# Layer 1's attention: exponentials over two PSUM banks at a time, row maxima over one bank at a time

## The diff under test

The scores get four banks, as two places of two banks: one exponential now covers both heads of a chunk, 1024 columns, instead of one head's 512. The maxima keep three banks, as three places of one: one maximum covers one head's 401 keys instead of two heads' 802. The numbers of matmuls, of columns and of bytes stay as they are; there are 416 exponentials instead of 832 and 1024 maxima instead of 512. TensorE waits once for both heads' scores, and once for each head's maximum. `TURN_AFTER`, the number of maxima between a step's last one and the transpose of its maxima, stays 2 and so counts half as many columns.

```diff
-    SCORE, MAXS, ACC = 0, 3, 7
-    SCORE_PLACES, MAX_PLACES = 3, 2
+    SCORE, MAXS, ACC = 0, 4, 7
+    SCORE_PLACES, MAX_PLACES = 2, 3
...
-            for i, (t, blk) in enumerate([(t, blk) for t in range(TT) for blk in range(BLOCKS)]):
-                order.append(("max", k, t, blk))
+            for i, (t, blk, h) in enumerate([(t, blk, h) for t in range(TT) for blk in range(BLOCKS) for h in range(G0)]):
+                order.append(("max", k, t, blk, h))
...
-        first_turn, per_step = order.index(("turn", 0)), BLOCKS * TT + 1
+        first_turn, per_step = order.index(("turn", 0)), BLOCKS * TT * G0 + 1
...
-        return MAXS + 2 * (n % MAX_PLACES)
+        return MAXS + n % MAX_PLACES
...
-                    for i in range(n * SUB, (n + 1) * SUB):
-                        act.wait_ge(score_done, i + 1)
-                        act.wait_ge(prob_used, i + 1)
-                        nc.scalar.activation(prob[0:r, i % NP, :], psum[0:r, SCORE + i % SCORE_PLACES, :], ACT.Exp, scale=DK1 ** -0.5).then_inc(exp_done, 1)
+                    for i in range(n * CC, (n + 1) * CC):
+                        act.wait_ge(score_done, (i + 1) * G0)
+                        act.wait_ge(prob_used, (i + 1) * G0)
+                        at_i = i * G0 % NP
+                        bank = SCORE + i % SCORE_PLACES * G0
+                        nc.scalar.activation(prob[0:r, at_i:at_i + G0, :], psum[0:r, bank:bank + G0, :], ACT.Exp, scale=DK1 ** -0.5).then_inc(exp_done, 1)
...
-                    t, blk = use[2:]
-                    out = mx[k % 2][:, blk, :].rearrange("p (h t) -> p h t", h=G0)[:, :, t]
-                    V.tensor_reduce(out, psum[:, place(n):place(n) + G0, 0:MAX_BLOCK], AX.X, ALU.max).then_inc(max_free, 1)
-                    if (t, blk) == (TT - 1, BLOCKS - 1):
+                    t, blk, h = use[2:]
+                    V.tensor_reduce(mx[k % 2][:, blk, h * TT + t:h * TT + t + 1], psum[:, place(n), 0:MAX_BLOCK], AX.X, ALU.max).then_inc(max_free, 1)
+                    if (t, blk, h) == (TT - 1, BLOCKS - 1, G0 - 1):
...
-                    for h in range(G0):
-                        rows = rows_of(h)
-                        mm = T.matmul(psum[:, place(n) + h, 0:MAX_BLOCK], q2[g % BUFS][rows, q0:q0 + P], k2[g % BUFS][rows, k0:k0 + MAX_BLOCK],
-                                      start=True, stop=True)
+                    rows = rows_of(h)
+                    mm = T.matmul(psum[:, place(n), 0:MAX_BLOCK], q2[g % BUFS][rows, q0:q0 + P], k2[g % BUFS][rows, k0:k0 + MAX_BLOCK], start=True, stop=True)
                     mm.then_inc(max_done, 1)
...
+                pe.wait_ge(exp_done, n * CC + cc + 1)
                 for h in range(G0):
-                    i = n * SUB + cc * G0 + h
+                    bank = SCORE + (n * CC + cc) % SCORE_PLACES * G0 + h
...
-                    pe.wait_ge(exp_done, i + 1)
-                    T.matmul(psum[0:r, SCORE + i % SCORE_PLACES, :], k2[g % BUFS][rows, t * P:t * P + r], q2[g % BUFS][rows, q0:q0 + CHUNK],
+                    T.matmul(psum[0:r, bank, :], k2[g % BUFS][rows, t * P:t * P + r], q2[g % BUFS][rows, q0:q0 + CHUNK],
...
-                    pe.wait_ge(exp_done, SCORE_PLACES + (n + 1) * SUB)
+                    pe.wait_ge(exp_done, SCORE_PLACES + (n + 1) * CC)
```

More of the change, by code:

```diff
@@ L2284, in fill_place @@
                 else:
-                    t, blk = use[2:]
-                    if (cp, t, blk) == (0, 0, 0):
+                    t, blk, h = use[2:]
+                    if (cp, t, blk, h) == (0, 0, 0, 0):
                         pe.wait_ge(loaded[g % BUFS], (g // BUFS + 1) * LOADS)
```

## The computation

```python
def _L1_xattn_ref(x1, x2, wq, wk, wv, wo, bo):
    ...
    q = (x1 @ wq.T).reshape(b, n, HEADS, HEAD_DIM).transpose(0, 2, 1, 3)
    k = (x2 @ wk.T).reshape(b, m, HEADS, HEAD_DIM).transpose(0, 2, 1, 3)
    v = (x2 @ wv.T).reshape(b, m, HEADS, HEAD_DIM).transpose(0, 2, 1, 3)
    dots = jnp.einsum('bhnd,bhmd->bhnm', q, k) * SCALE
    attn = jax.nn.softmax(dots, axis=-1)
    out = jnp.einsum('bhnm,bhmd->bhnd', attn, v)
    out = out.transpose(0, 2, 1, 3).reshape(b, n, DIM)
    return out @ wo.T + bo
...
    x = x + _L1_xattn_ref(_layernorm(x, axis=-1), ctx_1024, L1_xattn_wq, L1_xattn_wk, L1_xattn_wv, L1_xattn_wo, L1_xattn_bo)
```

## Where the time went without the edit

| | us |
|---|---|
| median of 3 runs | 1695.79 (1693.58 to 1699.75) |
| the profiled execution, its own time | 1695.1 |
| its span in the trace | 1693.4 |
| TensorE busy (matmuls) | 1462.7 (86%) |
| VectorE busy | 1125.7 (66%) |
| ScalarE busy | 912.6 (54%) |
| exponentials, line 2218, 832 instructions | 444.9 |
| maxima, line 2256, 512 instructions | 470.3 |

### Its profile

The page is one execution under the profiler, slowest core; times in us unless marked ns, Lnnn a source line. Parts: engine busy times, 40 slices in busy tenths (PEclk is TensorE's granted clock), DMA queues, the critical chain, the costliest instruction groups (busy, mean ns, idle before and its releaser), DMA issues. The chain is left out here.

```text
span 1693.4 us, 30285 instructions
## 1 busy us (share of the span) xinstructions
PE 1462.7 (86%) x9952; PEld 719.6 (42%) x9955; DVE 1125.7 (66%) x2613; ACT 912.6 (54%) x1912; POOL 461.6 (27%) x402
## 2 busy tenths in 40 slices
PE   7886999999979369997564999999999998729998
PEld 3433444444448336664330233333333323517776
DVE  8615777777735546674777999999999990701111
ACT  4553777777721023332120799999999987202221
POOL 7532666656622523333410000000000000331111
PEclk9997999999989679999775899999999999859999
DMA  6444222228246111110622000000000001423441
GB/s 214 141 137 159 86 86 87 86 86 227 63 148 216 72 54 55 56 52 23 198 87 45 18 18 2 18 18 2 18 18 2 2 2 35 150 104 109 137 145 52
DMA packets 102889, 136.72 MB, mean 81 GB/s; under 512 B 16463, under 2 KB 82902, under 8 KB 102366
## 3 DMA queue, kind: packets, MB, share of 16 engines
q1 hardware_dynamic: 96350, 121.11, 23.0%
q0 software_dynamic: 6400, 13.83, 2.4%
HBM read 78.96 MB, written 60.47 MB: 82 GB/s over the span
## 5 line engine op out<-in xcount | busy, mean ns | idle before, releaser
L2218 ACT ACTIVATE prob<-psum 128x512 f32<-128x512 f32 (+1 forms) x832 | 444.9, 595 | 82.5 <-PE psum L2308 71.1
L2256 DVE TENSOR_REDUCE mx<-psum 128x2 f32<-128x802 f32 x512 | 470.3, 987 | 21.6 <-PE psum L2292 20.6
L2322 PE MATMUL psum<-prob,big 128*32 128x256 f32 (+1 forms) x3328 | 265.9, 392 | 4.6 <-ACT accs L2212 4.6
L900 POOL TENSOR_SCALAR attention_room<-attention_room 128x416 f32<-128x416 f32 x128 | 200.2, 1564 | 172.5 <-DVE attention_room L934 172.4
L2292 PE MATMUL psum<-k,q 48*128 48x401 f16 x1024 | 183.7, 354 | 31.2 <-DVE mx L2256 15.5
L943 DVE CUSTOM_DVE_ANT_0 mask_area<-psum,mask_area 128x416 f32<-128x416 f32 x256 | 140.6, 587 | 51.5 <-PE psum L983 51.5
L910 ACT ACTIVATE attention_room<-mask_area,attention_room 128x416 f32<-128x416 f32 x256 | 162.1, 636 | 22.0 <-DVE attention_room L943 22.0
L2308 PE MATMUL psum<-q,k 49*128 49x512 f16 (+1 forms) x832 | 166.9, 386 | 0.0
L2402 POOL IOTA x_and_y<- 128x16 f32 x1 | 0.2, 162 | 557.8 <-POOLq L2181 557.8
L968 PE MATMUL psum<-mask_area,attention_room 128*64 128x512 f32 (+1 forms) x512 | 137.4, 616 | 1.0 <-DVE big L928 1.0
L919 ACT COPY mask_area<-psum 128x512 f32<-128x512 f32 (+1 forms) x128 | 95.4, 746 | 68.5 <-PE psum L1000 61.9
(11 more groups left out here) (271 smaller groups left out, 2099.3 us busy)
## 6 DMA issues: line engine op xcount, KB each, us to landing
xbuf_d<-zeros SPq DMA_DIRECT2D x8, 2064.0 KB, 10.5
big<-in_w SPq DMA_DIRECT2D x16, 1024.0 KB, 9.4
w<-in_w SPq DMA_DIRECT2D x2, 4096.0 KB, 23.5
xbuf_d<-zeros SPq DMA_DIRECT2D x1, 6168.0 KB, 29.8
rows<-xbuf_d SPq DMA_DIRECT2D x8, 771.0 KB, 4.8
rows<-xbuf_d SPq DMA_DIRECT2D x40, 129.0 KB, 2.1
qh_d<-high SPq DMA_DIRECT2D x32, 128.0 KB, 1.8
ql_d<-low SPq DMA_DIRECT2D x32, 128.0 KB, 1.9
```

The lines of the kernel that those rows point to most:

```text
L900: nc.gpsimd.tensor_scalar(prob[u % TLAG][:, 0, :], prob[u % TLAG][:, 0, :], recip[:, u % TLAG, 0:1], None, ALU.mult).then_inc(pool_scaled, 1)
L2218: nc.scalar.activation(prob[0:r, i % NP, :], psum[0:r, SCORE + i % SCORE_PLACES, :], ACT.Exp, scale=DK1 ** -0.5).then_inc(exp_done, 1)
L2256: V.tensor_reduce(out, psum[:, place(n):place(n) + G0, 0:MAX_BLOCK], AX.X, ALU.max).then_inc(max_free, 1)
L2322: mm = T.matmul(psum[s * VW:(s + 1) * VW, ACC, cols], vS[0:r, t, h * VW:(h + 1) * VW], prob[0:r, (n * SUB + s) % NP, cols], start=(t == 0 ...
```

## On the chip

The edit cost 1.7% of the run time.

The changed kernel takes 1724.12 us (median of 4 runs, 1722.23 to 1726.86) against 1695.12 us for the kernel before beside it; the ratio is 1.0168, with a 95% interval of 1.0153 to 1.0184. By that ratio it is slower by about 28.5 us; forecast were 40 us, with a range that began at 1724 us. The profiled execution took 1723.08 us, its span 1721.3.

A forecast was written before the change was run, and what follows sets the result against it. VectorE was taken to bound layer 1's attention: 1695.8 us + 42 (maxima cut) - 2.3 (last step's exponentials) + 1 (gaps and TensorE) = 1736 us, range 1724 to 1752, with a 0.90 chance of slower.

The forecast's parts named there:

- VectorE sets the pace: Layer 1's attention, steady stretch: VectorE busy 29.37 of 30.00 us, ScalarE 27.53; TensorE's 29.53 held to be much interleaved waiting.
- The cost of the cut: Layer 1's row maxima, all 16 steps: two one-bank maxima take 0.998 us instead of 0.916; 512 pairs, +42 us.
- The exponentials off the path: Layer 1's exponentials: cheaper but mostly hidden; only the last step, without maxima and paced by ScalarE, gains: -2.3 us.
- TensorE and the small gaps: Layer 1's attention: finer places may remove small VectorE gaps, separately awaited matmuls load TensorE more; together +1 us.
- The way to the other side: Layer 1's maxima: one-bank maximum costs half a two-bank one, 0.458 us; time about 1686 us; chance of faster 0.05.

## Review

### Why the prediction was right in its direction and too high in its size

The main cause is the one that it named: in layer 1's attention VectorE sets the pace, and cutting each row maximum over two banks (802 columns) into two over one bank (401) adds 512 instructions to it. Where VectorE does not wait, a pair takes 0.964 us from start to start instead of 0.900. The 32 pairs of a step thus cost 2.05 us more; 0.34 us of it come back, as VectorE waits less, and a step takes 32.69 us instead of 30.98. With only the maxima cut, and matmuls, places and exponentials left as they were, the kernel took 1725.2 us (ratio 1.0176, interval 1.0159 to 1.0193), as slow as with the whole change (1724.12 us, 1.0168, interval 1.0153 to 1.0184).

- **VectorE sets the pace: right.** It was busy for 29.37 of 30.00 us before and 29.67 after. Its lead was thin, though, and the prediction had set TensorE's 29.53 us aside as in good part waiting: with half of the columns of each maximum left unread, the step of the kernel before fell only from 30.98 to 30.06 us.
- **The cost of the cut, forecast as 42 us: right in kind, over a quarter too large.** This is the main term that failed. The forecast for a pair was a fixed 153 ns for the added instruction, less 71 ns in which it overlaps its neighbour. The duration of one maximum of 401 columns was well foreseen: 570 ns, and 567 was measured. The miss is in the overlap. The prediction divided the 14.65 us of 16 maxima inside a step by 16, which counts the last one's tail, and the starts that came late, as if VectorE needed them each time: 0.916 us. The first 32 maxima (28.89 us, in rows that it had) give 0.900 us and so an overlap of 87 ns; its sum would then have been 512 x (153 - 87) ns = 34 us. Measured are 0.964 - 0.900 = 0.064 us a pair, so 512 x 0.064 = 33 us; the overlap after the change is 567 - 482 = 85 ns.
- **The fixed cost is not all paid again.** The Trainium skill, page "VectorE: DVE Perf Modes", section "The TRN2 errata — SBUF-src ops pay a fixed extra latency per instruction", puts an instruction from PSUM to SBUF at 120 cycles plus one for each column, at 0.96 GHz. An estimate by it is 543 ns for 401 columns and 960 for 802; the traces show 567 and 987, so it agrees within 5%. Charged whole, the 125 ns of its fixed part for each of the 512 added instructions would be 64 us. The measured 64 ns a pair decide: some 85 ns of each instruction are hidden by the next.
- **The exponentials off the path: right, -2.3 us forecast.** After the last maxima, when only exponentials and products are left, the kernel gained 3.2 us in one trace and 1.7 in another. In the first the granted clock was 1.00 there throughout, in the second 0.95 on average. With 512-column exponentials put back into the changed kernel this stretch took 37.95 us, nearly the 38.09 before, so the gain is theirs. In the steady steps they gave nothing: 32.58 us with the narrow ones, 32.69 with the wide ones. A wide one's 0.9 us, for which the prediction had no row, was good: (18.33 - 1.025) / 19 = 0.911 us.
- **TensorE and the small gaps, +1 us: wrong, and near in one trace by luck.** In the 14 steady steps the pairs would add 448 x 0.064 = 28.7 us, and 24.0 were measured: 4.7 us came back. VectorE's idle time ahead of a step's maxima fell from 0.57 to 0.26 us. With the maxima alone cut the step was as short (32.67 us), so neither the finer places nor TensorE's separate matmuls are needed for this. Against it stands the first of the 16 steps with exponentials, which grew by 4.8 us in one execution and 0.4 in another beyond its pairs. It lasted 38.44 and 34.05 us instead of the steady 32.69, because TensorE's granted clock stayed at 0.50 (1.2 GHz) until about 957 us in the first and 950 in the second. The prediction had not considered the clock. The two nearly cancel in the first trace and come to -4.3 us in the second.
- **The way to the other side**, a one-bank maximum at just half of a two-bank one, would have needed 0.458 us; it took 0.482.

So the sum that the traces support is 32.8 us for the maxima, 4.7 us of waits back, 3.2 or 1.7 us back at the end, and 4.8 or 0.4 us more in the first step. That is 29.7 and 26.8 us; 29.7 and 26.75 us were measured for the stage in the two traces. What the wide exponentials save, ScalarE's busy time of 24.65 us of 30 where the narrow ones put back need 26.21, turned into ScalarE's waiting. Nor would the change as a whole have gained with VectorE relieved: with the maxima's columns cut by half, the kernel with the change took 31.19 us a step and the one without 30.06 (1687.5 against 1668.94 us, one execution each), and ScalarE waited for scores. What in TensorE's order of work costs this 1.1 us was not isolated.

### What to carry to other kernels

Look which engine has no idle time in the steady stretch before giving PSUM banks from one engine's instructions to another's: here banks moved from the engine at 98% to the one at 92%, and the loss was the first engine's added instructions. The price of cutting an instruction is the start-to-start time of two halves less that of the whole. It is read from a run in which the engine does not wait, as (length of the run less the last record) / (count less one). A run with late starts, divided by its count, gave 16 ns too many here, and 512 times that is 8 us. An engine that gets slower also waits less for the others, which gave back 0.34 of the 2.05 us a step. An engine that waits for others after it was sped up has shown only that it was not the limit.

### What the runs showed of the hardware

Where VectorE does not wait, a maximum takes 0.272 us from start to start for 200 columns (the kernel with the change and its columns cut), 0.482 for 401, and 0.900 for 802 in two banks. These lie on one line: 1.04 ns a column and some 64 ns for an instruction. An instruction's duration in the trace (its record) is longer, 567 ns for the 401 columns, as its last 85 ns lie under the next one.

That line leaves nothing for a second bank, and the records agree. One maximum of 400 columns in two banks (200 in each) took 574 ns on average, one of 401 columns in one bank 567; the two groups, first from the kernel before with its columns cut, then from the changed one with the exponentials undone:

```profile
L2256 DVE TENSOR_REDUCE mx<-psum 128x2 f32<-128x400 f32 x392 | 218.7, 574 | 127.6 <-PE psum L2292 125.5
```

```profile
L2255 DVE TENSOR_REDUCE mx<-psum 128x1 f32<-128x401 f32 x727 | 357.1, 567 | 1.8
```

The difference is not the second bank but the waiting, 127.6 us against 1.8: in both traces a maximum that started after an idle time shows a record some 10 ns longer, 576 ns in the first and 575 in the second, and one that started under its predecessor's record shows 566 ns in both.

TensorE's clock came to its full level at different times in executions of the same program, although TensorE was shown busy throughout (4.00 of 4.00 us) in the stretches at half clock just before the rise. In the changed kernel it was at 0.50 until about 957 us in one trace and about 950 us in another, some 60 and 50 us behind the stage's first maximum, and the first step took 38.44 and 34.05 us. The Trainium skill, page "TensorE: Matmul & The Clock Gate", section "Part 1: The HAM clock gate (the "warmup" mystery)", says that the throttled clock is the default, that activity releases it, and that the moment of release varies by about half a microsecond either way from run to run. These two traces agree that it varies, but by more: some 7 us.
